# A linear-attention layer with a routed expert layer on one core: chunk rows across experts, row loads by counted sequences, and sends held to TensorE's milestones

**Profile.** The page is one execution under the profiler, slowest core; times in us unless marked ns, Lnnn a source line. Parts: engine busy times, 40 slices in busy tenths (PEclk is TensorE's granted clock), DMA queues, the critical chain, the costliest instruction groups (busy, mean ns, idle before and its releaser), DMA issues. The chain is left out here.

```text
span 538.4 us, 7473 instructions
## 1 busy us (share of the span) xinstructions
PE 338.5 (63%) x2233; PEld 295.0 (55%) x2233; DVE 272.1 (51%) x1009; ACT 163.3 (30%) x365; POOL 208.3 (39%) x227
## 2 busy tenths in 40 slices
PE   4686777829529529349157151699999999885000
PEld 4474556618418418247146120699899889785000
DVE  8448237617505506418235231268676757653291
ACT  3623225204114114124011011255545555432000
POOL 2001720560640640732714727136555555445100
PEclk9978757955955957858756567799999999999555
DMA  7899800010110000100000000433133312111699
GB/s 194 285 414 419 340 28 1 34 55 1 34 35 1 33 33 0 36 16 5 25 7 6 12 3 8 132 91 106 35 113 108 108 39 90 31 39 36 242 394 315
DMA packets 35170, 52.55 MB, mean 98 GB/s; under 512 B 4807, under 2 KB 27431, under 8 KB 33089
## 3 DMA queue, kind: packets, MB, share of 16 engines
q1 hardware_dynamic: 28480, 41.43, 21.7%
q0 software_dynamic: 6656, 10.72, 6.2%
HBM read 22.95 MB, written 33.16 MB: 104 GB/s over the span
## 5 line engine op out<-in xcount | busy, mean ns | idle before, releaser
L441 POOL DMA_INDIRECT places<-xs,spot x128 | 125.1, 978 | 210.5 <-issue 210.5
L457 POOL DMA_INDIRECT shares<-yo,row_tokens x80 | 79.9, 999 | 81.4 <-issue 60.5
L1162 DVE SCALAR_TENSOR_TENSOR hid_lo<-bank,hid_hi 128x512 fp32r<-128x512 f32 x80 | 53.0, 687 | 22.5 <-issue 12.9
L859 ACT ACTIVATE hid_hi<-bank 128x512 fp32r<-128x512 f32 x80 | 46.3, 605 | 26.9 <-PE bank L668 14.2
L668 PE MATMUL bank<-rt_hi,w_hi 128*128 128x256 f32 x160 | 48.5, 303 | 3.2 <-DVE rt_lo L1144 2.5
L668 PE MATMUL bank<-hid_hi,w_hi 128*128 128x256 f32 x160 | 48.3, 302 | 1.5 <-DVE yo L1181 1.5
L668 PE MATMUL bank<-rt_lo,w_hi 128*128 128x256 f32 x160 | 45.2, 283 | 0.0
L668 PE MATMUL bank<-rt_hi,w_lo 128*128 128x256 f32 x160 | 45.2, 282 | 0.0
L668 PE MATMUL bank<-hid_hi,w_lo 128*128 128x256 f32 x160 | 45.1, 282 | 0.0
L668 PE MATMUL bank<-hid_lo,w_hi 128*128 128x256 f32 x160 | 45.1, 282 | 0.0
L514 PE MATMUL bank<-ident,g_sb 128*128 128x128 f32 x8 | 3.3, 418 | 63.5 <-issue 36.8
(11 more groups left out here) (143 smaller groups left out, 754.3 us busy)
## 6 DMA issues: line engine op xcount, KB each, us to landing
shares<-zeros SPq DMA_DIRECT2D x8, 1024.0 KB
pair<-shares SPq DMA_DIRECT2D x8, 1024.0 KB, 11.6
places<-empty SPq DMA_DIRECT2D x8, 720.0 KB, 9.3
rows<-places SPq DMA_DIRECT2D x8, 576.0 KB
xs<-in_L_attn_x_dram SPq DMA_DIRECT2D x8, 512.0 KB, 4.9
out_dram<-xs SPq DMA_DIRECT2D x8, 512.0 KB, 6.1
w<-L_ffn_experts_inter_dram SPq DMA_DIRECT2D x8, 256.0 KB, 8.8
w<-n_L_ffn_experts_out_dram SPq DMA_DIRECT2D x8, 256.0 KB
```

The source lines that it names most:

```text
L441: g.indirect_dma_start(out=places, out_offset=bass.IndirectOffsetOnAxis(ap=spot[:, b.n, k, t:t + 1], axis=0), in_=xs[:, b.n, t, :], in_off ...
L457: g.indirect_dma_start(out=shares, out_offset=bass.IndirectOffsetOnAxis(ap=row_tokens[:, e.u, t:t + 1], axis=0), in_=yo[:, e.u, t, :], in_ ...
L859: f(hid_hl[0][:, v, 2 * h:2 * h + 2, :].rearrange("p i n -> p (i n)"), bank[2 + 2 * v + h][:], ACT.Relu).then_inc(h_hi_ready, 1)
L1162: v.scalar_tensor_tensor(out=lo, in0=bank[2 + 2 * w + h][:], scalar=0.0, in1=hi.bitcast(F32), op0=ALU.max, op1=ALU.subtract).then_inc(h_lo ...
```

**Timings so far.**

| | us |
|---|---|
| median of 3 runs | 536.74 (536.04 to 537.78) |
| the profiled execution | 540.11 |
| its span, first to last instruction | 538.4 |
| busy: TensorE matmul | 338.5 (63%) |
| busy: TensorE weight load | 295.0 (55%) |
| busy: VectorE | 272.1 (51%) |
| busy: GpSimd | 208.3 (39%) |
| busy: ScalarE | 163.3 (30%) |
| mean granted clock of TensorE | 0.778 |

**Task.**

```
x = x + attn(layernorm(x))            # q, k = elu(.) + 1
#   kv = sum over s of k^T v; out = (q kv) / max(q . sum k, 1e-6); out @ w_out.T
x = x + ffn(layernorm(x))
# ffn: logits = x @ W_router.T + b_router; w = softmax(logits); top 2 per token
#   capacity = ceil(T / e * 1.25) = 1280 with T = 8192, e = 8
#   order = argsort(-routing_mask, axis=0, stable=True)[:capacity]
#   hmid = relu(inputs_tokens @ experts_inter[e]); out = hmid @ experts_out[e]
#   combined.at[used_tokens].add(out * inputs_weights)
```

**Change tried.** It has five parts.

1. `places` is laid out so that a chunk of 256 rows of an expert is contiguous, and the chunks go in the order first chunk of all experts, second chunk of all experts, and so on (40 chunks, c = m x 8 + e). Each has one load into one of 8 row buffers (one an expert).
2. TensorE counts, once sequences 0 to 6 are placed, the rows that each expert has after each of them (count). VectorE makes `needs` from it: how many sequences must have landed for chunk m of expert e (find_needs). SyncE reads `needs` into a register and waits with it on `landed`, which GpSimd raises by one when all 16 sends of a sequence have arrived.
3. GpSimd's sends go in eight pairs. For sequences 0 to 6 the third to eighth pair each wait for a milestone of TensorE (keep_head for sequence 0, keep_step for the others). For sequence 7 no condition in keep_step is met.
4. The centring of W1 goes into TensorE's steps 8 and 9 (NB is 8), in two banks by turns; W1 and W2 of all 8 experts are split in the sequence steps (W2 one a step) and held in SBUF. The pass over the bank in between, the 20 warm-up transposes and the splits in the expert stage go.
5. All loops are unrolled; `yo` and its tokens have 16 buffers; the pair buffer has 8. Token numbers are copied for each chunk, the weights are read from the rows themselves. Early buffers share room with later ones.

The diff, cut to its core:

```diff
-    places_v = places.rearrange("(e p t) c -> e p (t c)", e=E, p=P)
+    blank_v = places.rearrange("(e p t) c -> e p (t c)", e=E, p=P)
+    places_v = places.rearrange("(e m p t) c -> e m p (t c)", e=E, m=NCH, p=P)
...
+            def load_w2(e):
+                wait(sp, w2_lo_ready, e - 1)
+                sp.dma_start(w2[:, e % 2], w2_v[e]).then_inc(w2_in[e % 2], ON_QUEUE)
...
+            for e in range(2, E):
+                load_w2(e)
+            sp.wait_ge(needs_set, 1)
+            for c in range(CHUNKS):
+                m, e = divmod(c, E)
+                wait(sp, yo_ready, c - E + 1)
+                sp.wait_ge(landed, sp.value_load(needs[0:1, m, e:e + 1], min_val=1, max_val=NB))
+                sp.dma_start(rows[:, e].rearrange("p t c -> p (t c)"), places_v[e, m]).then_inc(rows_in[e], ON_QUEUE)
+            for c in range(CHUNKS - KEPT, CHUNKS):
+                sp.wait_ge(shared[c % KEPT], (c // KEPT + 1) * (PAIR * ON_QUEUE))
...
+            def arrived(b):
+                pool.wait_ge(sent[b], TILES * TOP * ON_QUEUE)
+                pool.sem_inc(landed, 1)
...
+            def keep_step(n, t):
+                if t == 2 and n + 2 <= NB:
+                    pool.wait_ge(y_made, (n + 2) * CH)
+                elif t == 3 and n + 3 <= NB:
+                    pool.wait_ge(g_made, n + 3)
+                elif t == 4 and n + 3 <= NB:
+                    pool.wait_ge(kv_made, n + 3)
+                elif t == 4 and n + 2 == NB:
+                    pool.wait_ge(x1_turned[1], NB)
+                elif t == 5 and n + 3 <= NB:
+                    pool.wait_ge(o_made, (n + 2) * CH + 1)
+                elif t == 5 and n + 2 == NB:
+                    pool.wait_ge(logits_made, NB)
+                elif t == 6 and n + 4 <= NB:
+                    pool.wait_ge(x_turned[0], n + 4)
+                elif t == 7 and n + 4 <= NB:
+                    pool.wait_ge(k_made, (n + 3) * CH + 1)
+                elif t == 7 and n + 3 == NB:
+                    pool.wait_ge(o_made, NB * CH)
+                elif t == 7 and n + 2 == NB:
+                    pool.wait_ge(pos_made, NB)
+            def keep_head(t):
+                if t == 2:
+                    wait(pool, kv_made, 2)
+                elif t == 3:
+                    wait(pool, o_made, CH + 1)
+                elif t == 4:
+                    wait(pool, x_turned[0], 3)
+                elif t == 5:
+                    wait(pool, o_made, CH + 2)
+                elif t == 6:
+                    wait(pool, y_made, CH + 1)
+                elif t == 7:
+                    wait(pool, y_made, CH + 2)
             def send(b):
 
                 for t in range(TILES):
+                    if b.n == 0:
+                        keep_head(t)
+                    else:
+                        keep_step(b.n, t)
                     for k in range(TOP):
                         if t == 0 and k == 0:
                             pool.wait_ge(empty_stored, E * ON_QUEUE)
                             pool.wait_ge(spots_ready, b.n + 1)
...
+                        if t == TILES // 2 and k == 0 and b.n > 0:
+                            arrived(b.n - 1)
                         g.indirect_dma_start(
                             out=places, out_offset=bass.IndirectOffsetOnAxis(ap=spot[:, b.n, k, t:t + 1], axis=0),
                             in_=xs[:, b.n, t, :], in_offset=None, bounds_check=E * CAP - 1,
-                            oob_is_err=False).then_inc(sent[b.u], ON_QUEUE)
+                            oob_is_err=False).then_inc(sent[b.n], ON_QUEUE)
...
+            arrived(NB - 1)
+            pool.wait_ge(zeros_stored, NB * ON_QUEUE)
+            for c in range(CHUNKS):
+                pool.wait_ge(yo_ready, c + 1)
+                pool.sem_inc(pool_going, 1)
+                for k in range(PAIR):
+                    g.indirect_dma_start(
+                        out=shares,
+                        out_offset=bass.IndirectOffsetOnAxis(ap=row_tokens[:, c % KEPT, k:k + 1], axis=0),
+                        in_=yo[:, c % KEPT, k, :], in_offset=None, bounds_check=ROWS - 1,
+                        oob_is_err=False).then_inc(shared[c % KEPT], ON_QUEUE)
 
...
+            def centre_w1(e):
+                if e == 0:
+                    pe.wait_ge(w1_in, E * ON_QUEUE)
+                    pe.wait_ge(centre_set, 1)
+                    pe.wait_ge(phik_ready, NB * CH)
+                elif e == 1:
+                    pe.wait_ge(phiq_ready, NB * CH)
+                wait(pe, w1_lo_ready, e - 1)
+                mm(w1_bank(e)[:], centre[:], w1[:, e, :], start=True, stop=True).then_inc(w1_centred, 1)
+            def count():
+                pe.wait_ge(spots_ready, NB - 1)
+                mm(b_g[:, 0:(NB - 1) * E], ones_bf[:], seen[:, 1:NB, :].rearrange("p b e -> p (b e)"),
+                   start=True, stop=True).then_inc(counts_made, 1)
 
...
+                if t == NB + 1:
+                    centre_w1(7)
...
+                if t == NB:
+                    centre_w1(0)
...
-            pe.wait_ge(spots_ready, NB)
-            pe.wait_ge(centre_set, 1)
-            pe.wait_ge(w1_in, E * ON_QUEUE)
-            for e in range(E):
-                mm(bank[e][:], centre[:], w1[:, e, :], start=True, stop=True).then_inc(w1_centred, 1)
-            for u in range(2):
-                pe.wait_ge(sent[u], NB // 2 * TILES * TOP * ON_QUEUE)
-            for k in range(WARM_UP):
-                if k == 0:
-                    pe.wait_ge(w1_kept_act, E // 2)
-                    pe.wait_ge(w1_kept_dve, E // 2)
-                turn(bank[2][:, 0:P], ident[:], ident[:])
...
+            def turn_rows(c):
+                e, v = c % E, c % 2
+                pe.wait_ge(rows_in[e], (c // E + 1) * ON_QUEUE)
...
+            def w1_hi(e):
+                act.wait_ge(w1_centred, e + 1)
+                nc.scalar.copy(w1_hl[0][:, e], w1_bank(e)[:]).then_inc(w1_hi_ready, 1)
+            def w2_hi(e):
+                act.wait_ge(w2_in[e % 2], (e // 2 + 1) * ON_QUEUE)
+                nc.scalar.copy(w2_hl[0][:, e].rearrange("p i d -> p (i d)"),
+                               w2[:, e % 2].rearrange("p i d -> p (i d)")).then_inc(w2_hi_ready, 1)
...
+            def find_needs():
+                dve.wait_ge(limits_set, 1)
+                dve.wait_ge(counts_made, 1)
+                v.tensor_tensor(
+                    short[:], b_g[:, 0:(NB - 1) * E].rearrange("p (a b e) -> p a e b", a=1, e=E).to_broadcast([P, NCH, E, NB - 1]),
+                    limit[:].rearrange("p (m a b) -> p m a b", a=1, b=1).to_broadcast([P, NCH, E, NB - 1]),
+                    ALU.is_lt).then_inc(needs_chain, 1)
+                dve.wait_ge(needs_chain, 1)
+                v.tensor_reduce(late[:], short[:], AX.X, ALU.add).then_inc(needs_chain, 1)
+                dve.wait_ge(needs_chain, 2)
+                v.tensor_scalar(needs[:], late[:], 1.0, None, ALU.add).then_inc(needs_set, 1)
...
+            def weigh_out(c):
+                e, w, r = c % E, c % 2, c % KEPT
+                if c == 0:
+                    dve.wait_ge(empty_stored, E * ON_QUEUE)
+                    dve.wait_ge(zeros_stored, NB * ON_QUEUE)
+                wait(dve, shared[r], c // KEPT * (PAIR * ON_QUEUE))
                 dve.wait_ge(y_turned, c + 1)
-                if m == 0:
-                    dve.wait_ge(tags_kept, e.n + 1)
+                v.tensor_copy(row_tokens[:, r], rows[:, e, :, D + E + e:D + E + e + 1].rearrange("p t a -> p (t a)").bitcast(I32))
                 for k in range(PAIR):
-                    j = m * PAIR + k
-                    ins = v.tensor_scalar(yo[:, e.u, j, :], bank[6 + w][:, 256 + k * P:256 + (k + 1) * P],
```

More of the change, by code:

```diff
@@ L197, in moe_layer @@
[L197 to L208 removed]
+        row_tokens = sb("row_tokens", [P, KEPT, PAIR], I32)
@@ new lines, in moe_layer @@
+        with nc.sbuf_tensor("pair", [P, NB, TILES, TOP, D], F32) as pair:
+            pass
+        w1_hl = [sb(f"w1_{h}", [P, E, I], F32R) for h in ("hi", "lo")]
+        w2_hl = [sb(f"w2_{h}", [P, E, IB, D], F32R) for h in ("hi", "lo")]
+        with nc.sbuf_tensor("x1t", [P, CH, 512], F32) as x1t:
+            pass
+        rt_hl = [sb(f"rt_{h}", [P, 2, PAIR * P], F32R) for h in ("hi", "lo")]
+        with nc.sbuf_tensor("w_raw", [P, 4, P], F32) as w_raw:
+            pass
+        with nc.sbuf_tensor("short", [P, NCH, E, NB - 1], F32) as short, \
+                nc.sbuf_tensor("late", [P, NCH, E], F32) as late:
+            pass
@@ L290, in run, with walk, w1_bank @@
                 step(doer(Seq.fixed(t), t, t), t)
[L292 to L337 removed]
+        def walk(rows, hidden, late, last):
+            rows(0)
+            for c in range(CHUNKS):
+                if c + 1 < CHUNKS:
+                    rows(c + 1)
+                hidden(c)
+                if c >= 2:
+                    last(c - 2)
+                if c >= 1:
+                    late(c - 1)
+            last(CHUNKS - 2)
+            late(CHUNKS - 1)
+            last(CHUNKS - 1)
```

(11 more changed lines are left out.)

308 lines of the change are left out of this document (131 added, 177 removed).

**Outcome.** New time over old: 0.857, so faster.

| us | before | after |
|---|---|---|
| median | 536.39 (535.36 to 537.78) | 460.14 (456.29 to 461.84, 4 runs) |
| the profiled execution, its span | 540.11, 538.4 | 461.84, 459.9 |
| last `spot` | 315.8 | 265.7 |
| last chunk's result copied | 494.3 | 416.8 |
| mean granted clock | 0.778 | 0.825 |

The ratio of the times is 0.857, 95% interval 0.851 to 0.863: 14.3% less time. The forecast was 466, the range 432 to 502.

The account below looks back on a forecast made before the run. Long runs of GpSimd sends holding TensorE's signals were taken as the bound. Last spot 264 + 22.4 + 39 x 3.45 + 2 = 423; + 44 = 467 span; + 1.7 - 3.4 gives 466 us, range 432 to 502.

Parts of the forecast that it names:

- The reading of the bound: Sequence stage: a run of three or more GpSimd sends holds TensorE's signals until it pauses; 15.1 of 37.5 us are hold.
- The period: Spot to spot in the sequences with spaced sends: 30 us, from a walk giving about 31, bounds 22.4 and 37.5.
- The floor: A sequence's time with no hold, added up from trace rows: 22.4 us.
- The single intervals: Spot-to-spot times at the ends: 37 us for the first, 26 for the last with centring and splits added.
- The row loads: Expert stage: loads waiting on counted sequences let rows be turned within 1 us of the last spot; no chunk waits.
- The last train: Sequence 7's sixteen sends go unbroken beside the first chunks and hold some 14 us, releasing at spot + 22.4.
- The chunk: Expert stage: 3.45 us a chunk, between 3.36 and 3.68, with splits gone and experts taken in turn.
- The tail: Behind the last chunk: last shares, pair loads and output take 44 us.
- The rule on the port: Skill text speaking against spacing the sends: if it were all, spacing would buy nothing and the last rival's sum, 519, hold.
- Rival (a): GpSimd becomes the bound and holds all but vanish: period 25, 436 us; chance 0.16.
- Rival (b): Pairs of sends merge into long runs again: period 35, 499 us; chance 0.17.
- Rival (c): Each pair of sends holds TensorE in full, 3.5 us: period 50.4, 590 us; chance 0.04.

Follow-up runs that it names:

- kernel 1: The kernel after with the milestone waits taken out, each sequence's sixteen sends back to back: 512.86 us, 0.953 of the kernel before.
- kernel 6: The kernel after without milestones and without the sends of sequences 1 to 5: 426.88 us, 0.795 of the kernel before.
- kernel 7: The kernel after with a GpSimd memset and wait between pairs replacing milestones in sequences 0 to 5: 464.55 us, 0.865 of the kernel before.
- kernel 9: The kernel after without milestones, with a short GpSimd memset and wait after every second send, shares included: 432.51 us, 0.817 of the kernel before.
- kernel 3: The kernel before with only the milestone waits added to its sends: 480.77 us, 0.896 of the kernel before.
- kernel 2: The kernel after with every row load waiting for all 8 sequences instead of the counted number: 467.57 us, 0.872 of the kernel before.

**Why the prediction was right, point by point.**

**The reading of the bound** held: the engines alternate because a run of sends delays what TensorE has finished, and a pause ends the delay. Kernels 1, 6, 7 and 9 show it from four sides: the milestones out, the sends out, a pause from GpSimd alone, and a pause of 1 us after every pair. In the kernel after a hold beside a run of six ends 1.2 to 1.4 us behind the last send (176.76 and 178.15).

That a hold lasts until GpSimd pauses is true of these short runs only. In the trains of 16 shows the exception: five copies of g wait beside a train of the kernel before, and four of them start 0.1 to 5.0 us ahead of its end. One of the four, by the timeline:

```profile
103.75 1.05 PE L508 MATMUL bank<-xn,phik 128*128 128x129 f32 x8
...
113.99 0.27 ACT L747 COPY g_sb<-bank 128x129 f32<-128x129 f32 x1 [6.52 <-remote]
...
118.02 0.97 POOL L441 DMA_INDIRECT places<-xs,spot  x1 [0.30 <-issue]
```

The product is over at 104.80, the copy starts at 113.99, and the train goes on until 118.99. So in a long run a result gets through now and then; what lets it through, no trace shows.

**The period**: forecast 30 between 22.4 and 37.5, measured 28.5. The picture of pairs that merge into runs of four and more was right in kind, but the runs are longer, 6 and 8, so the walk that gave 31 isn't what happened; that it came out near 28.5 is partly luck. The floor was mis-sized, 18.8 instead of 22.4. I added it up along one chain of steps, behind a hold with the clock at 0.70; how much of the difference is the clock's, no run separates.

**The single intervals** were off and cancel. First interval 42.8 for 37. The milestones gave what I took: kernel 3, which has nothing else of the change, takes 37.9, 9 us less than the 47.1 before, although keep_head's milestones are reached while the first pairs go out and 12 of sequence 0's 16 sends make one run there as well as after (from 52.1 on). The term that was missing is the 4.9 us that the rest of the change adds in this interval. I had charged nothing there and put W2's splits inside the 30; whether it is they, no run tells. Last interval 29.3 for 26: the centring and splits cost 5.8 (kernel 1) where I charged 5, but spacing gave 33.5 - 29.3 = 4.2 where I had 11 less 4, that is 7. The sum is 214.8 for the 213 forecast: that it fits is luck, for 9 us too little in these two intervals stand against five times 1.5 too much.

**The row loads** were worth some 7 us (kernel 2), and no chunk waited for a late sequence. The first rows were turned at 263.1, 2.6 us ahead of the last spot, where I had said within 1.

**The last train** was forecast to release at spot + 22.4, 1.3 behind its last send, and did so at spot + 21.4 (287.10), 0.7 ahead of its end. In between the copy at 278.63 got through, so that it was two holds, of 5.14 and 5.98 us of ScalarE's time, where I had one of some 14. From there 39 chunks of 3.30 us give 415.8; the last copy is at 416.8. The 2 us charged for cold products were not to be seen.

**The chunk** is 3.30 us and not 3.45: 23 of them lie between the copies at 318.86 and 394.83 of the kernel after. It is the one term outside the bounds that I gave it (3.36 to 3.68). 39 x 0.15 = 6 us, and with the 2 above it is the difference between 159 and 151.1. The lower bound came from the earlier trace rows, whose best stretch still had 0.33 us idle and 125 matmuls for 130; it was not a clean one. In the kernel after none is lost, and its pairs stand apart, by the timeline of GpSimd's queue:

```profile
329.89 0.97 POOL L481 DMA_INDIRECT shares<-yo,row_tokens  x1 [1.06 <-issue]
331.17 0.97 POOL L481 DMA_INDIRECT shares<-yo,row_tokens  x1 [0.31 <-issue]
333.18 0.97 POOL L481 DMA_INDIRECT shares<-yo,row_tokens  x1 [1.04 <-issue]
```

2.25 us of sends and 1.04 of pause: the pace of the chunks happens to be that of kernel 9's pairs.

**The tail** was 43.1 for 44.

**The rule on the port.** ScalarE and VectorE waiting on TensorE's products beside a run of sends isn't what the Trainium skill, SBUF — State Buffer, section "SBUF: two separate sides", lets one expect: TensorE and ScalarE never wait on anyone, only VectorE and GpSimd lock each other out. A memset of 1.08 us on GpSimd in each pause did no harm (134 matmuls in 20 us, kernel 7), which agrees with it; the sends do harm with VectorE idle too (0.00 of 16 us in kernel 7). The hold is something besides.

**Rival (a)**, GpSimd as the bound at 436, was a fair picture of another kernel: kernel 9 is it, at 432.5. I had put that state out of reach because 20.2 of 22.4 us were sends. It was in reach, because GpSimd may lag behind by a sequence or more without anyone waiting for it, as long as it keeps its pauses. **Rival (b)** described the runs better than the forecast (up to 8 sends together) and their price worse. **Rival (c)** can't be: pairs alone cost little in kernel 9, whose spots of sequences 3 to 5 are 19.2 and 19.9 us apart, beside some 12 sends each, against 18.8 without any. Not one wait of ScalarE or VectorE between 100 and 200 us ended by "remote" there.

**Not settled**: whether the product itself or only the signal of its end is late; why a second send in a row is harmless, a third costs a little and a fourth nearly as much as a sixth; and what lets a result through in the middle of a long run. The trace shows no event in between. Nor was it tried whether plain DMAs from GpSimd do the same. The amount of data is no explanation by itself: 34 GB/s were moved beside one hold, and 8 GB/s beside the longest of kernel 7 (271.5 to 287.5 us).

**What to carry to other kernels.**

When two engines take turns though neither needs the other, look at the waits that the trace can put down to no instruction, and at what runs unbroken beside them: here GpSimd's indirect DMAs. A pause of 1 us made by GpSimd itself after every second or third send did more here than milestones of another engine (0.806 and 0.817 against 0.857), which tie the pauses to its progress and let the pairs merge when it is fast. Then count GpSimd's own pace, group and pause, against the rest of the kernel: a queue that falls behind must not catch up by leaving the pauses out while TensorE still has work.

**What the runs showed of the hardware that was not expected.**

- 2 sends and a pause of 0.96 us: a sequence takes 19 to 25 us. 3 sends: 20 to 26. 4 sends: 26 to 31, as with runs of 6 and 8. A run of 16: 37.6. The step lies between three sends and four, and the rate of the sends doesn't explain it.
- A hold has no length of its own: in a run of 34 sends a result was held for 21.87 us of ScalarE's time, in one of 16 for 11.35, in one of 6 for 4.65. Beside the runs of six of the kernel after it ends 1.2 to 1.4 us behind the last send; in runs of 16 and 34 results also get through in the middle, and one came 4.9 us after the end.
- A memset of 128 x 32 takes 0.15 us on GpSimd; with the wait for it 0.96 us pass between two sends, where 0.30 pass without.
